# Four per-step bank rescales of a fused attention and FFN kernel, dealt two and two to ScalarE and VectorE

### What does this kernel compute?

```python
x = L0_attn_x                                  # 16 x 512 x 512, float32
xn = _layernorm(x, axis=-1)
s = _L0_attn_ref(xn, Ws, Wa, Wo, bo)           # causal attention of rank 64, then Wo
# the FFN, for 16 batches of 512 tokens; I = 1408 = 11 x 128, H = 512 = 4 x 128
w_gu = _dequant_fp4(gate_up_packed, gate_up_scales, 128)    # one scale per row and group of 128 inputs
w_down = _dequant_fp4(down_packed, down_scales, 128)
gate, up = split(einsum('bsh,oh->bso', xn, w_gu))
h = silu(gate) * up
y = einsum('bsi,hi->bsh', h, w_down)
g = silu(y / sqrt(mean(y * y, -1) + 1e-6))
out = x + s * g
```

### What was edited?

Bank y[2] is rescaled by VectorE in place of ScalarE, in every step. ScalarE keeps y[0] and y[1]; VectorE has y[2] and y[3]. In ScalarE's list `down_scale(i, 2)` stood after the tanh of a step (and the aux read behind it, where there is one); in VectorE's list it stands directly ahead of `down_scale(i, 3)`, which itself stands ahead of the gate product. TensorE's list and all semaphores stay. The core of the diff, from the steady part of a batch:

```diff
@@ ScalarE, in iteration()
                 gate_scale(5, 0)
                 gate_tanh(4)
                 aux_read(9)
-                down_scale(2, 2)
                 gate_scale(5, 1)
                 down_scale(3, 0)
...
@@ VectorE, in iteration()
                 up_scale(4, 1)
                 gated_half(1)
+                down_scale(2, 2)
                 down_scale(2, 3)
                 aux_read(9)
                 gate_product(4)
                 up_scale(4, 2)
...
                 up_scale(5, 1)
                 next_norm(1)
+                down_scale(3, 2)
                 down_scale(3, 3)
                 gate_product(5)
                 aux_read(11)
                 up_scale(5, 2)
```

More of the change, by code:

```diff
@@ L1015, in iteration @@
                     gate_tanh(-1)
-                    down_scale(-3, 2)
                     for i in (-2, -1):
-                        for k in range(3):
+                        for k in range(2):
                             down_scale(i, k)
@@ L1055, in iteration @@
                     aux_read(6)
-                    down_scale(0, 2)
                     gate_scale(3, 1)
@@ L1064, in iteration @@
                     aux_read(8)
-                    down_scale(1, 2)
                     gate_scale(4, 1)
@@ L1084, in iteration @@
                     aux_read(14)
-                    down_scale(3, 2)
                     gate_scale(6, 1)
@@ L1094, in iteration @@
                     aux_read(17)
-                    down_scale(4, 2)
                     gate_scale(7, 1)
@@ L1104, in iteration @@
                     aux_read(20)
-                    down_scale(5, 2)
                     gate_scale(8, 1)
@@ L1115, in iteration @@
                     aux_read(23)
-                    down_scale(6, 2)
                     gate_scale(9, 1)
@@ L1127, in iteration @@
                     aux_read(27)
-                    down_scale(7, 2)
                     aux_rest(26)
@@ L1147, in iteration @@
                 aux_read(1)
-                down_scale(-2, 2)
                 gate_scale(1, 1)
@@ L1154, in iteration @@
                 gate_scale(2, 0)
-                down_scale(-1, 2)
                 gate_tanh(1)
@@ L1492, in iteration @@
                 if not work:
+                    down_scale(-3, 2)
                     down_scale(-3, 3)
@@ L1496, in iteration @@
                     hidden(-1)
-                    down_scale(-2, 3)
-                    down_scale(-1, 3)
+                    for i in (-2, -1):
+                        down_scale(i, 2)
+                        down_scale(i, 3)
                     for t in range(TT):
@@ L1532, in iteration @@
                     next_bn(3)
+                    down_scale(0, 2)
                     down_scale(0, 3)
@@ L1541, in iteration @@
                     next_stats()
+                    down_scale(1, 2)
                     down_scale(1, 3)
@@ L1570, in iteration @@
                     next_norm(3)
+                    down_scale(4, 2)
                     down_scale(4, 3)
@@ L1577, in iteration @@
                     up_scale(7, 1)
+                    down_scale(5, 2)
                     down_scale(5, 3)
@@ L1585, in iteration @@
                     up_scale(8, 1)
+                    down_scale(6, 2)
                     down_scale(6, 3)
@@ L1594, in iteration @@
                     up_scale(9, 1)
+                    down_scale(7, 2)
                     down_scale(7, 3)
@@ L1611, in iteration @@
                 up_scale(0, 1)
+                down_scale(-2, 2)
                 down_scale(-2, 3)
@@ L1621, in iteration @@
                 next_bn(1)
+                down_scale(-1, 2)
                 down_scale(-1, 3)
```

### What did one profiled run look like?

One profiled execution on the slowest core, in us unless ns is written; L12 is line 12 of the kernel. 1 busy time (PEld: TensorE's weight loads), 2 busy tenths in 40 slices (PEclk: granted clock), 3 DMA queues, 4 the chain that ended last, 5 costly groups with the idle time before them and its releaser, 6 DMA issues. The chain is left out here.

```text
span 1531.2 us, 19962 instructions
## 1 busy us (share of the span) xinstructions
PE 1438.9 (94%) x6702; PEld 839.7 (55%) x6702; DVE 1163.0 (76%) x1927; ACT 1104.9 (72%) x2007; POOL 506.6 (33%) x654
## 2 busy tenths in 40 slices
PE   4878999999999999999999999999999999999995
PEld 3444555555555555555555555555556555555553
DVE  7775696968769687786868779686876968778585
ACT  4556776777777677786767877677777777777675
POOL 1121242433424243242433424243342424324243
PEclk9999999999999999999999999999999999999998
DMA  4001001020110102011020200101011010201002
GB/s 126 1 0 42 1 28 56 14 70 1 35 49 21 63 1 83 1 35 49 14 69 1 67 17 28 55 15 69 1 35 49 29 55 9 75 1 36 21 14 83
DMA packets 32164, 54.31 MB, mean 35 GB/s; under 512 B 6319, under 2 KB 6842, under 8 KB 32062
## 3 DMA queue, kind: packets, MB, share of 16 engines
q1 hardware_dynamic: 27630, 51.69, 10.0%
q10 hardware_dynamic: 4432, 1.34, 0.4%
HBM read 36.24 MB, written 16.78 MB: 35 GB/s over the span
## 5 line engine op out<-in xcount | busy, mean ns | idle before, releaser
L350 PE MATMUL ring<-x,w_gu 128*128 128x512 f16 x2816 | 819.4, 384 | 38.9 <-DVE th L1399 18.7
L926 ACT ACTIVATE ring<-ring,ratio 128x512 f32<-128x512 f32 x528 | 349.3, 662 | 124.9 <-PE ring L350 123.2
L1390 DVE TENSOR_SCALAR ring<-ring,ratio 128x512 f32<-128x512 f32 x528 | 393.5, 753 | 58.1 <-PE ring L350 53.5
L1754 POOL CAST h_hi<-h 128x512 fp32r<-128x512 f32 x176 | 107.3, 610 | 960.1 <-DVE h L1411 960.1
L375 PE MATMUL y<-h_hi,wd 128*128 128x512 f32 x704 | 406.0, 577 | 5.1 <-POOL h_lo L1756 3.1
L350 PEld LDWEIGHTS ring<-x,w_gu 128*128 128x128 f16 x2816 | 187.9, 98 | 388.3 <-issue 222.5
L948 ACT ACTIVATE y<-y,ratio_d 128x512 f32<-128x512 f32 x480 | 317.4, 662 | 0.3 <-PE y L376 0.3
L376 PE MATMUL y<-h_lo,wd 128*128 128x512 f32 x704 | 279.1, 397 | 0.0
L1756 POOL TENSOR_TENSOR h_lo<-h,h_hi 128x512 fp32r<-128x512 f32 x176 | 228.2, 1297 | 14.1
L1399 DVE SCALAR_TENSOR_TENSOR th<-th,ring 128x512 f32<-128x512 f32 x176 | 120.2, 683 | 101.6 <-ACT th L937 99.7
L375 PEld LDWEIGHTS y<-h_hi,wd 128*128 128x128 f32 x704 | 134.5, 191 | 96.3 <-POOL h_lo L1756 20.9
(11 more groups left out here) (132 smaller groups left out, 1805.9 us busy)
## 6 DMA issues: line engine op xcount, KB each, us to landing
fin<-in_L_attn_x_dram SPq DMA_DIRECT2D x64, 256.0 KB, 3.0
out_dram<-fin SPq DMA_DIRECT2D x64, 256.0 KB, 2.0
xn<-in_L_attn_x_dram SPq DMA_DIRECT2D x15, 1024.0 KB, 5.7
xn<-in_L_attn_x_dram SPq DMA_DIRECT2D x4, 256.0 KB, 6.1
att<-in_L_attn_Wo_dram SPq DMA_DIRECT2D x1, 1024.0 KB, 10.3
fin<-_ffn_gate_up_packed_dram ACTq DMA_DIRECT2D x2, 352.0 KB, 6.9
fin<-n_L_ffn_down_packed_dram ACTq DMA_DIRECT2D x1, 352.0 KB, 12.9
bias<-in_L_attn_bo_dram SPq DMA_DIRECT2D x1, 256.0 KB, 10.8
```

Source lines behind the costliest of these rows:

```text
L350: last = nc.tensor.matmul(bank[:, :], w_gu[:, k, o:o + P], x16[:, parity, part, k, :], start=(k == 0 and part == 0), stop=(part == 1), ski ...
L926: nc.scalar.activation(bank[:, :], bank[:, :], ACT.Copy, scale=ratio[:, G % STEPS, k:k + 1])\
L1390: nc.vector.tensor_scalar(bank[:, :], bank[:, :], ratio[:, n, k:k + 1], None, ALU.mult)\
```

### What were the times without the change?

| | |
|---|---|
| time, median of 3 | 1532.09 us (1530.62 to 1532.41) |
| the profiled execution | 1532.96 us, span 1531.2 us |
| TensorE matmuls (PE) busy | 1438.9 us, 94% |
| VectorE (DVE) busy | 1163.0 us, 76%, 1927 instructions |
| ScalarE (ACT) busy | 1104.9 us, 72%, 2007 instructions |
| GpSimd (POOL) busy | 506.6 us, 33% |
| mean granted TensorE clock | 0.991 of full speed |

### What happened to the run time?

Slower: a run takes 2.8% more time than it did.

The changed kernel took 1575.45 us (median; 1574.8 to 1577.81) against 1532.25 us before in the same comparison: a ratio of 1.0285, 95% interval 1.0268 to 1.0303, slower by 43.2 us. The profiled execution had a span of 1573.7 us, and TensorE's mean granted clock was 0.992 of full speed against 0.991 before, so the clock has no part in it.

A forecast was written before the change was run, and what follows sets the result against it. The prediction took TensorE, 94% busy, to bound the kernel. A loss of 1.2 us a batch, some 19 us over 16 batches, less a few us for ScalarE's relief, gave 1549 us, with a range of 1526 to 1575 us.

The forecast's parts named there:

- The direction: The whole kernel: slower by over 0.2%, chance 0.66, against 0.21 for faster and 0.13 for within 0.2%.
- the path: The moved rescale stands right ahead of VectorE's gate product and delays it, for which TensorE already waits 18.7 us.
- The two steps that were read closely: Two late steps: gate product delayed by up to 0.47 us in one; nothing absorbs 0.75 us in the other.
- three steps of eleven that each lose about 0.4 us, 1.2 us a batch: Estimated loss from the delayed gate product in each batch, some 19 us over 16 batches.
- 19 less a little: Net loss: some 19 us over 16 batches, less a few us for ScalarE's relief.
- early in a batch VectorE waits longer for the tanh: Early steps of a batch: VectorE's wait for ScalarE's tanh is longer, so the addition should cost nothing there.
- The premise that TensorE bounds the kernel: TensorE is busy 94% of the span; changes on the other two engines count only where they move its waits.
- a few us: Gain taken off the loss where ScalarE's relief brings a tanh or a gate rescale forward.
- The contrary case: TensorE's 18.7 and 8.5 us waits are mostly ScalarE's lateness; about 15 us goes, giving 1517 us; faster has chance 0.21.

### Why was the prediction right in its direction and wrong in its size?

**The main cause.** The kernel went from 1532.25 to 1575.45 us because VectorE got one more instruction per step, and in six of a batch's eleven steps its list has at most 0.28 us of idle time directly ahead of the gate product. In these steps the product and what stands behind it in VectorE's list come up to 0.66 us later, and TensorE waits for several of them. (The gate product is VectorE's instruction that frees the gate bank; the times of steps below are intervals from one gate product to the next, so that 6 to 7 is the interval that ends with the product of step 7.) Adding such an instruction to VectorE alone, with ScalarE's list untouched, took 1580.95 against 1531.18 us, 49.8 us more; moving the rescale only in the five other steps took 1527.96 us, no loss at all.

**The direction was right, and the path in part.** The prediction put the cost on VectorE's gate product, whose delay reaches TensorE. TensorE's wait for it grew from 18.7 us in 18 places to 34.1 us in 33, and its weight loads' wait from 50.5 to 83.8 us. Of the 2.86 us a batch by which TensorE's matmuls fall behind, 1.63 us arise there. Most of the rest arises behind the product, at matmuls that wait for att, an attention output that VectorE writes (0.75 us), and for VectorE's rescales of up banks (0.38 us), which the prediction did not count.

**The two steps that were read closely came out nearly as sized, one of them partly by luck.** For the step with 0.28 us of idle time ahead of the product (4 to 5) it gave a delay of up to 0.47 us; the interval grew by 0.30 us. For the step with none (5 to 6) it gave 0.75 us; the interval grew by 0.62 us. But there it took TensorE's pair at 755.00 for the one that waits for the product, and its start for the product's end, which is 755.12. That pair waits for ScalarE. The one that waits for the product started at 755.92, with 0.80 us to spare, and lost nothing. The interval grew all the same, because VectorE had no idle time in front of the product, and TensorE was held up behind it, by 0.34 us at the first matmuls that wait for att. The prediction also took the record's 0.75 us as the price, but back to back such instructions start 0.66 us apart on VectorE: two in a row took 1.41 us, one 0.75 us. The Trainium skill (VectorE: DVE Perf Modes, section on the TRN2 errata) has a table by which VectorE takes 120 + 512 cycles at 0.96 GHz for 512 elements from PSUM to SBUF, an estimate of 0.66 us. The trace of the kernel in which VectorE writes to a spare tile in SBUF agrees, with 0.66 us from one start to the next (1267.12 to 1267.78); the rescale of the change, which goes back to PSUM, has the same 0.66 us.

**The step that failed is the term "three steps of eleven that each lose about 0.4 us, 1.2 us a batch".** Six steps lose, from 0.30 to 0.66 us each, 3.34 us a batch, and 0.47 us comes back later in the batch; the 2.86 us that are left are more than twice the 1.2 us, and the kernel lost 43 us where the prediction had 19 less a little. Most of the failure is the count: it held that "early in a batch VectorE waits longer for the tanh" and so nothing would be lost there. That is true of the gate products of steps 0 and 1, with 2.07 and 0.89 us of idle time ahead of them, and was carried over to the next three. Steps 2, 3 and 4 have 0.14, 0.00 and 0.00 us, and the intervals that end with them lost 1.76 us of the 3.34 us. Step 4 is also the one step of a middle batch in which TensorE visibly stood for the product before the change, 0.81 us each time. The total of 99.7 us that VectorE waits for the tanh before the change is real; it is just that most of it lies ahead of the products of steps 0, 1, 7, 9 and 10. The rest of the failure is the size: the three late intervals, 4 to 5, 5 to 6 and 7 to 8, lost 1.58 us and not 1.2 us. The "about 0.4 us" lay below both of the prediction's own readings, 0.47 and 0.75 us, and no reason was given for it.

**The premise that TensorE bounds the kernel failed in part.** In the middle of a batch TensorE, 94% busy, was not the bound. Between the products of steps 3 and 4 VectorE was idle for 0.2 us of 7.92 us and set the pace: the interval grew by 0.66 us, which is what one more rescale takes there. A page of totals (VectorE 76%, ScalarE 72%) hides that.

**The relief was sized rightly.** The prediction took off "a few us" for ScalarE's shorter list. Leaving the same rescales out of ScalarE's list with VectorE's untouched gave 3.0 us (1528.2 us). The rescales it left out all stood behind a tanh in ScalarE's list. One instruction that the change moved, the scaled write of y[2] at a batch's end, stood ahead of the tanh of step 1, although `down_scale(i, 2)` was described as standing behind the tanh; the interval that ends there took 8.53 us before and after. The contrary case, that ScalarE's lateness caused the waits for the gate product and 15 us would come back, fell with it: that wait stayed at exactly 18.7 us. What the relief gave back was another wait, for xt_hi, a tile of the next batch that ScalarE writes (4.5 us in 15 places before, none listed after).

**The other place tried on VectorE was worse.** With the rescale directly behind the gate product in place of ahead of it the kernel took 1604.85 us, slower by another 29 us. In the full intervals the time stayed as with the change. Three that the change had not lengthened (6 to 7, 8 to 9 and 9 to 10) then took 0.36 to 0.66 us more than in the kernel before, as TensorE stood for what VectorE runs behind the product: in step 7 it was 0.65 us, for a read of the aux bank that came a rescale later.

The Trainium skill (Perfetto Trace Analysis, section Optimizing Scalar/DVE Operations) says that where VectorE is saturated it may pay to offload work to ScalarE. The runs agree with that from the other side: taking it back cost 43.2 us where VectorE was full in part of each batch, and nothing in the five steps where it was not.

### What carries over to other kernels?

When work is dealt from one engine to another, compare idle time step by step and not over the span: the receiving engine here was 76% busy and had no room in over half of the steps. What counted here is the idle time directly ahead of the instruction that others wait for, and only for an instruction placed there; idle time earlier in the step, and work placed behind, did not help. Read all steps of a repeating pattern before a figure from two of them is multiplied, and deal the work differently per step where the room differs. Before a wait is called tight, find in the waiting engine's list the very instruction that waits: the matmul that starts next need not be the one.

### What did the runs show of the hardware?

The same VectorE instruction took very different times. The gated half (L1481 before, two inputs of 128x512 in SBUF, written back to SBUF) took from 0.75 to 1.45 us over its 64 runs. In 44 of them it took 0.90 us or more, and each of these began while a GpSimd instruction on two tiles of 128x512 ran, and ended 0.55 us behind that one's end. The other 20 took 0.75 us. 16 of those had GpSimd's records beside them for at most 7% of their time; three, at the end of the run, had a GpSimd instruction on 128x1 beside them for 60 to 73% of it; and the last began 0.14 us ahead of the end of a large one and ahead of the start of the next. The one at 736.99, which took 1.44 us, began while GpSimd's subtraction ran. GpSimd before, beside that stretch:

```profile
735.92 0.61 POOL L1754 CAST h_hi<-h 128x512 fp32r<-128x512 f32 x1 [5.46 <-DVE h L1411]
736.61 1.27 POOL L1756 TENSOR_TENSOR h_lo<-h,h_hi 128x512 fp32r<-128x512 f32 x1
```

That subtraction ended at 737.88, and the gated half 0.55 us later. The Trainium skill (SBUF — State Buffer, section SBUF: two separate sides) says that a VectorE instruction with two SBUF inputs and a GpSimd instruction that reads SBUF take a shared pair of ports in turn, the later one waiting for the whole of the earlier one. The 44 long runs fit that; of the three beside a GpSimd instruction on 128x1, one began 0.10 us behind its start and did not wait for it. No run here took GpSimd's work away to show the cause. It matters in this kernel since 0.7 us of a full step (3 to 4) is that stretch, as much as a rescale costs.
